# One joint norm for the last two quads of heads, sums by ScalarE, and the attention transposes of batch 0 moved within pair 11

**Profile.** How to read it: one execution, slowest core, us unless ns; L and a number is a source line. 1 busy time by engine, 2 the same in 40 slices (tenths; PEclk the granted TensorE clock), 3 DMA queues, 4 the chain that set the end, 5 groups by cost and what they waited for, 6 DMA issues and landing times.

```text
span 88.3 us, 2083 instructions
## 1 busy us (share of the span) xinstructions
PE 77.0 (87%) x694; PEld 41.8 (47%) x696; DVE 66.4 (75%) x160; ACT 57.7 (65%) x120; POOL 44.2 (50%) x116
## 2 busy tenths in 40 slices
PE   4949599779799999999999999879898899999920
PEld 1238575233234342543425344234254698989910
DVE  3288579999999999898997779974634791558681
ACT  0053467466977779588997889897974664299200
POOL 6670888854576775666744631448200060722240
PEclk9999999999999999999999999999999999999999
DMA  1987999665626249062199970000000000000101
GB/s 28 290 271 146 317 395 195 123 133 112 122 59 119 59 58 121 14 119 59 33 132 252 369 288 9 0 0 0 0 0 7 0 0 0 0 4 0 33 30 59
DMA packets 14090, 8.74 MB, mean 99 GB/s; under 512 B 11648, under 2 KB 12672, under 8 KB 14080
## 3 DMA queue, kind: packets, MB, share of 16 engines
q1 hardware_dynamic: 13504, 8.02, 39.5%
q10 hardware_dynamic: 576, 0.60, 2.3%
HBM read 5.60 MB, written 0.26 MB: 66 GB/s over the span
## 4 chain that ended last, share of the span: by engine, by line
PE 54%; DVE 23%; ACT 8%; issue 6%; DMA 3%; POOL 2%; POOLq 1%; ACTq 0%; DVEq 0%
PE bankV L1014 12%; DVE nmax L674 12%; PE bankB L1002 9%; PE T L926 7%; PE pairA L977 5%; PE pairA L1063 5%; ACT pr L473 4%; DMA xs<-x_in 3%; PE pairA L1014 2%; PE bankB L1078 2%; PE pairA L1078 2%; PE bankV L1078 2%; ACT oT L428 2%; PE bankB L918 2%; PE bankB L1063 2%
## 5 line engine op out<-in xcount | busy, mean ns | idle before, releaser
L674 DVE TENSOR_REDUCE nmax<-pairA 128x2 f32<-128x1024 f32 x32 | 38.3, 1222 | 4.0 <-PE pairA L977 3.5
L473 ACT ACTIVATE pr<-bankB 128x512 f32<-128x512 f32 x64 | 35.0, 597 | 6.9 <-PE bankB L1002 6.3
L1002 PE MATMUL bankB<-qB,kT 64*128 64x256 bf16 x128 | 21.0, 272 | 1.3 <-ACT pr L473 1.1
L1014 PE MATMUL bankV<-pr,vx 128*9 128x256 f32 x224 | 17.3, 381 | 0.4 <-ACT oT L428 0.4
L977 PE MATMUL pairA<-kT,qT 64*128 64x512 bf16 x64 | 16.6, 379 | 0.6 <-DMA kT<-kst 0.5
L1002 PEld LDWEIGHTS bankB<-qB,kT 64*128 64x128 bf16 x128 | 7.2, 94 | 11.3 <-issue 4.0
L322 POOL TENSOR_TENSOR rstd<-veps,half 128x2 f32<-128x2 f32 (+1 forms) x8 | 5.0, 627 | 13.5 <-DVE veps L612 8.4
L346 POOL CAST qst<-nmax 128x4 bf16<-128x4 f32 x14 | 2.8, 201 | 15.0 <-DVE nmax L674 15.0
L530 ACT ACTIVATE pr<-pairA,b1e 128x256 f32<-128x256 f32 x12 | 5.3, 465 | 2.4 <-PE pairA L1063 2.4
L1063 PE MATMUL pairA<-h2T,w1e 128*128 128x256 f32 x24 | 6.6, 384 | 0.0
L1014 PEld LDWEIGHTS bankV<-pr,vx 128*9 128x9 f32 x224 | 3.4, 88 | 6.1 <-issue 5.9
(11 more groups left out here) (155 smaller groups left out, 133.0 us busy)
## 6 DMA issues: line engine op xcount, KB each, us to landing
w1s<-w_in SPq DMA_DIRECT2D x4, 512.0 KB, 6.9
w2s<-w_in SPq DMA_DIRECT2D x4, 512.0 KB, 6.1
cT<-ctx_in SPq DMA_DIRECT2D x2, 256.0 KB, 4.2
w<-w_in ACTq DMA_DIRECT2D x2, 128.0 KB, 3.0
xs<-x_in SPq DMA_DIRECT2D x1, 256.0 KB, 3.0
out_dram<-yo SPq DMA_DIRECT2D x4, 64.0 KB, 1.6
row<-rows_in ACTq DMA_DIRECT2D x1, 197.0 KB, 3.8
row<-rows_in ACTq DMA_DIRECT2D x1, 128.0 KB, 4.3
```

Of the source, the lines that this page charges most:

```text
L473: nc.scalar.activation(pr[:, q % 2, (i % 2) * 2 + j, 2 * half_:2 * half_ + 2, :], bankB[k % 2][:, :].rearrange("p (t s) -> p t s", t=2), A ...
L674: nc.vector.reduce_max(nmax[:, i, t, :], pairA[c % PAIRS][:, :, :], axis=AX.X, negate=True).then_inc(a_read, 1)
L1002: last = nc.tensor.matmul(bankB[c % 2][:, t * S:(t + 1) * S], kT[rows, i, kt * P:(kt + 1) * P], qB[rows, i % RING, :], start=True, stop=True)
L1014: last = nc.tensor.matmul(bank[32 * n:32 * n + DK + 1, first:first + S], vx[:, b * KT + kt, 4 * quad + n, :], pr[:, q % 2, n, kt, :], star ...
```

**Timings so far.**

| what | before |
|---|---|
| measured time, three runs | 89.84, 90.09, 91.31 us |
| the profiled execution: its time, its span | 90.3 us, 88.3 us |
| TensorE busy | 77.0 us (87%) |
| VectorE busy | 66.4 us (75%) |
| ScalarE busy | 57.7 us (65%) |
| GpSimd busy | 44.2 us (50%) |
| chain that ended last | PE 54%, DVE 23%, ACT 8%, issue 6% |
| granted TensorE clock, all 40 slices | 9 (of tenths of full speed; 9 is 90% or more) |

**Computes.**

```python
# B, S, D = 2, 256, 128; context 512 rows; 16 heads of 8; 8 experts of width 512, top 2
x = x + tanh(g_xattn) * attention(layernorm(x), ctx, ctx, Wq, bq, Wk, bk, Wv, bv, Wo, bo)
h2 = layernorm(x)
rw = softmax(h2.mean(axis=1) @ Wr + br)        # one routing for each batch element
w, e = top_k(rw, 2); w = softmax(w)
y = h2 + sum(w[s] * (gelu(h2 @ W1[e[s]] + b1[e[s]]) @ W2[e[s]] + b2[e[s]]) for s in range(2))
out = x + tanh(g_ffn) * (layernorm(y) * gamma + beta)
```

**Patch.** The norms of quads 6 and 7 become one (`O`, 3); its first two transposes run ahead of up matmul 0, the other two behind it. ScalarE copies quad 6's output and sums from the values' bank for it, VectorE quad 7's. The matmul on zeros ahead of the last values is gone. The attention transposes of batch 0 go behind the last second-pass scores of pair 11, with ScalarE's copy between that pair's third and fourth exponentials. The first layer of batch 0's second expert is picked by ScalarE instead of VectorE. The routing shares of batch 0 are computed ahead of the joint norm, one small operation of the routing is folded into another, and TensorE's order in the tail and two steps of GpSimd's are changed.

```diff
-EARLY = {11: ("attnT", 0), 14: ("router", 0)}
+EARLY = {14: ("router", 0)}
+MIDDLE = {11: ("attnT", 0)}
 LATE = {6: ("O", 0), 10: ("O", 1), 11: ("proj", 0), 13: ("h2T", 0), 14: ("O", 2)}
 T0_ORDER = [("hT", 1)] + [("stack", _i) for _i in range(GROUP)] + [("bvo", 0), ("max", 0)]
 for _i in range(UNITS):
     T0_ORDER += [EARLY[_i]] if _i in EARLY else []
     T0_ORDER += [("max", _i + 1)] if _i + 1 < UNITS else []
+    T0_ORDER += [MIDDLE[_i]] if _i in MIDDLE else []
     T0_ORDER += [LATE[_i]] if _i in LATE else []
-T0_ORDER += [("Oq", 6), ("Oq", 7), ("attnT", 1), ("proj", 1), ("h2T", 1), ("router", 1)]
-O_ORDER = [("O", 0), ("O", 1), ("O", 2), ("Oq", 6), ("Oq", 7)]
+T0_ORDER += [("O", 3), ("attnT", 1), ("proj", 1), ("h2T", 1), ("router", 1)]
...
                 what, n = name
-                before = O_ORDER.index(name) - 1
-                if what == "O":
+                if n > 0:
+                    act.wait_ge(t0_filled, uses_up_to(T0_ORDER, ("O", n - 1)))
+                if n < 3:
                     act.wait_ge(pv_done, 2 * n + 2)
-                    if before >= 0:
-                        act.wait_ge(t0_filled, uses_up_to(T0_ORDER, O_ORDER[before]))
                     act_copy(oT[:, :, :], bankV[:, :].rearrange("p (n s) -> p n s", n=2)).then_inc(oT_ready, 1)
                 else:
-                    act.wait_ge(pv_done, n + 1)
-                    act.wait_ge(t0_filled, uses_up_to(T0_ORDER, ("O", 2)))
-                    act_copy(oT[:, n % 2, :], bankV[:, 0:S]).then_inc(oT_ready, 1)
+                    act.wait_ge(pv_done, QUADS - 1)
+                    act_copy(oT[:, 0, :], bankV[:, 0:S]).then_inc(oT_ready, 1)
...
-            def pick_up_last(experts):
+            def pick_up_last(b, experts):
 
                 act.wait_ge(ld_w1, 16 * PIECES)
                 act.wait_ge(ld_col, 16)
                 e = experts[1]
-                act_copy(w1e[:, 1, 1, 0:P], w1s[:, bass.ds(e * F, P)]).then_inc(w1e_last, 1)
-                act_copy(b1e[:, 1, 1, :], col[:, bass.ds(e * FT, FT)]).then_inc(w1e_last, 1)
-                act_copy(w1e[:, 1, 1, P:F], w1s[:, bass.ds(e * F + P, F - P)]).then_inc(w1e_last, 1)
+                act_copy(w1e[:, b, 1, 0:P], w1s[:, bass.ds(e * F, P)]).then_inc(w1e_last[b], 1)
+                act_copy(b1e[:, b, 1, :], col[:, bass.ds(e * FT, FT)]).then_inc(w1e_last[b], 1)
+                act_copy(w1e[:, b, 1, P:F], w1s[:, bass.ds(e * F + P, F - P)]).then_inc(w1e_last[b], 1)
...
             for i in range(UNITS):
                 exps(i, 0)
-                if EARLY.get(i) == ("attnT", 0):
-                    attnT_copy(0)
                 exps(i, 1)
                 if ACT_FROM <= i + 1 < UNITS:
                     qB_copy(i + 1)
                 exps(i, 2)
+                if MIDDLE.get(i) == ("attnT", 0):
+                    attnT_copy(0)
                 exps(i, 3)
                 if i % 4 == 1 and 5 <= i < UNITS - 2:
                     o_copy(("O", (i - 5) // 4))
                 if i == UNITS - 1:
-                    o_copy(("Oq", 6))
+                    o_copy(("O", 3))
...
+            pick_up_last(0, experts)
             gelu(0, 0)
+            pick_down(0, 0, experts)
             gelu(0, 1)
-            pick_down(0, 0, experts)
             gelu(0, 2)
             gelu(0, 3)
+            pick_down(0, 1, experts)
             gelu(0, 4)
-            pick_down(0, 1, experts)
             gelu(0, 5)
             gelu(0, 6)
             h2T_copy(1)
             gelu(0, 7)
             experts = load_experts(1)
-            pick_up_last(experts)
+            pick_up_last(1, experts)
...
-                link(nc.vector.max(largest[:, b, 0, :], rt[:, b, 0, :]))
-
-                nc.vector.tensor_scalar(rt[:, b, 1, :], rt[:, b, 0, :], largest[:, b, 0, 0:1], SMALLEST_LOG,
+                link(nc.vector.max(zin[:, b, 1, :], zin[:, b, 0, :]))
+                nc.vector.tensor_scalar(zcut[:, b, :, :], zin[:, b, :, :], zin[:, b, 1, 0:1], SMALLEST_LOG,
                                         ALU.subtract, ALU.max).then_inc(z_ready, 1)
-                link(nc.vector.tensor_scalar(largest[:, b, 1, :], largest[:, b, 0, :], largest[:, b, 0, 0:1],
-                                             SMALLEST_LOG, ALU.subtract, ALU.max))
-
                 dve.wait_ge(z_ready, 2 * b + 1)
-                nc.vector.max_index(idx[:, b, :], largest[:, b, 1, :], rt[:, b, 1, :]).then_inc(idx_ready, 1)
+                nc.vector.max_index(idx[:, b, :], zcut[:, b, 1, :], zcut[:, b, 0, :]).then_inc(idx_ready, 1)
...
             route_top(0)
-            pick_up(0, 1)
+            load_expert(0, 1)
             last_o_copy()
-            o_sums(("Oq", 6))
-            o_norm(("Oq", 6))
-            o_sums(("Oq", 7))
-            o_norm(("Oq", 7))
+            route_shares(0)
+            o_sums(("O", 3))
+            o_norm(("O", 3))
             last_attnT_copy()
-            route_shares(0)
             residual(1)
...
+                if name == ("O", 3):
+                    for m in range(2):
+                        if m == 0:
+                            pe.wait_ge(oT_ready, 4)
+                        else:
+                            up(0, 0)
+                            pe.wait_ge(oT_last, 1)
+                        for t in range(QT):
+                            last = nc.tensor.transpose(T0[:, (2 * t + m) * P:(2 * t + m + 1) * P],
+                                                       oT[:, m, t * P:(t + 1) * P], ident[:, :])
+                    last.then_inc(t0_filled, 1)
...
                 scores_b(i, 3)
+                if i in MIDDLE:
+                    small(MIDDLE[i])
                 if q >= 0:
                     values(q, r + 1)
                 if i in LATE:
                     small(LATE[i])
 
             pe.wait_ge(a_read, PAIRS * UNITS)
-            nc.tensor.matmul(lastV[:, :], zeros[:, 0:P], zeros[:, :], start=True, stop=True)
             for kt in range(KT):
                 values(QUADS - 1, kt)
-            small(("Oq", 6))
-            up(0, 0)
-            small(("Oq", 7))
+            small(("O", 3))
             up(0, 1)
+            up(0, 2)
             small(("attnT", 1))
-            up(0, 2)
+            up(0, 3)
             small(("proj", 1))
-            up(0, 3)
             for n in range(3):
                 down(0, n)
                 up(0, n + 4)
-            add_base(0)
             small(("h2T", 1))
             down(0, 3)
+            up(0, 7)
             small(("router", 1))
-            up(0, 7)
+            add_base(0)
             down(0, 4)
...
             output_base(0)
             router_powers(0)
             norm_power(B + 1)
+            router_powers(1)
             output_base(1)
-            router_powers(1)
```

More of the change, by code:

```diff
@@ L145, in build @@
         rt = sb("rt", [P, B, 8, E])
+        zin = sb("zin", [P, B, 2, E])
+        zcut = sb("zcut", [P, B, 2, E])
         top = sb("top", [P, B, E])
-        largest = sb("largest", [P, B, 2, E])
         idx = sb("idx", [P, B, E], u32)
@@ L183, in build @@
         k_transposed, q_transposed = sem("k_transposed"), sem("q_transposed")
-        w1e_last = sem("w1e_last")
+        w1e_last = [sem(f"w1e_last{n}") for n in range(B)]
         x2_ready = sem("x2_ready")
@@ L372, in router_powers @@
                 pool.wait_ge(z_ready, 2 * b + 1)
-                power(euler[:, :], rt[:, b, 1, :], rt[:, b, 2, :], ez_ready)
+                power(euler[:, :], zcut[:, b, 0, :], rt[:, b, 2, :], ez_ready)
                 pool.wait_ge(z_ready, 2 * b + 2)
@@ L525, in gelu @@
                 act.wait_ge(up_done, 2 * FT * b + n + 1)
[L526 to L529, removed]
+                if n == FT:
+                    act.wait_ge(w1e_last[b], 2)
+                elif n == 0:
+                    act.wait_ge(w1e_ready, 3 * (b + 1))
                 nc.scalar.activation(hid[:, b, n, :], upBank[n % 4][:, 0:S], ACT.Gelu,
@@ L699, in o_view @@
                 what, n = name
[L700 to L704, removed]
+                width = 8
+                o = T0[:, :].rearrange("p (t h c) -> p t h c", t=QT, c=32)
+                sums = rs[:, n * QT * width:(n + 1) * QT * width].rearrange("p (t h) -> p t h", t=QT)
+                b, column = n // 2, 64 * (n % 2)
                 target = attn[:, b * QT:(b + 1) * QT, column:column + width * DK]
@@ L716, in o_norm @@
                 o, sums, target, width = o_view(name)
-                dve.wait_ge(rs_ready, O_ORDER.index(name) + 1)
+                dve.wait_ge(rs_ready, name[1] + 1)
                 nc.vector.tensor_tensor(target, o[:, :, :, 0:DK],
@@ L743, in route_logits @@
                 dve.wait_ge(ld_rest, 16)
-                nc.vector.scalar_tensor_tensor(rt[:, b, 0, :], T0[:, 0:E], 1.0 / S, br,
+                nc.vector.scalar_tensor_tensor(zin[:, b, 0, :], T0[:, 0:E], 1.0 / S, br,
                                                ALU.mult, ALU.add).then_inc(t0_read, 1)
@@ L1024, in small @@
```

(10 more changed lines are left out.)

**Estimate beforehand.** It took a busy TensorE in pair 11 and a dependent chain from last values to router in the tail as bounds; pair 11 counted zero, the tail's 0.5 us stayed, 0.5 to 0.6 off 90.09: 89.5 us, range 88.8 to 90.1.

**After the run.** New time over old: 0.9885, so faster.

| | before | after |
|---|---|---|
| median of 18 runs each | 90.28 us | 89.19 us |
| lowest, highest | 89.84, 91.50 us | 88.86, 91.29 us |
| profiled execution: time, span | 90.3, 88.3 us | 90.1, 88.0 us |
| ratio, 95% interval | | 0.9885, 0.9854 to 0.9916 |

The change saves about 1.0 us of 90.28 (1.15%; 0.8 to 1.3 us by the interval). The spans of the 18 runs after fall into two groups, 86.8 to 87.1 us (12 runs) and 87.8 to 88.0 (6 runs); the profiled one is of the second. It lost its microsecond in the first 18 us, in code that the change does not touch, and so the two profiles can't be compared by their starts.

What follows compares the result with a forecast made beforehand.

Steps and rivals of the forecast that it cites:

- forecast gain of 0.5 at the second layer norm's transposes: Tail: batch 1's norm transposes start near 72.6 instead of about 73.1 us, the router's matmul near 73.7 instead of 74.18.
- the last values end about 0.2 us earlier: Tail: without the matmul on zeros ahead of them, the last values end about 0.2 us earlier.
- zero, at best 0.1 us: Pair 11: the same 0.44 us of TensorE work moves from first to second half; counted as zero, at best 0.1 us.
- The second layer norm was forecast to end 0.36 us earlier: Batch 1's norm in the tail: its end at 72.90 us moves only by the 0.36 gained at the attention transposes.
- only a part of a round: Joint norm: one round, waiting for up matmul 0, puts the attention transposes at 67.42 us against 67.78, a gain of 0.36.
- earlier shares would start the down matmuls sooner and leave TensorE dry ahead of the second norm: Tail: first down matmuls start about 1.2 us earlier; most is lost, as TensorE runs dry before batch 1's norm.
- the remark that the base's matmuls had held these transposes: Tail of the kernel before: the base's matmuls held the transposes of batch 1's norm until about 73.1 us.
- The feared way to a slower kernel: ScalarE: attention copy delays pair 11's last exponentials and projection, weight copies precede first GELU; both biting, 90.6 us; slower by over 2%: 0.04.

**Why the prediction was right in direction and range, and its gain too small.**

**What the change gained, and by what.** The time fell from 90.28 to 89.19 us, 1.0 us by the ratio 0.9885 (0.9854 to 0.9916). Followed in the traces from pair 10's first exponentials to the first statistics of batch 1's last layer norm, the way took 38.09 us before and 36.70 after, 1.39 less, which is also what the spans of many executions lost (88.3 to 86.9 us). The main cause is that TensorE no longer waits, or makes others wait, at three places of one dependent chain. 0.67 us comes ahead of the last values: 0.24 from pair 11 and 0.43 from the matmul on zeros. Another 0.82 comes between the last values and the copy of the second layer norm's transposes. There the norm ends sooner, and the matmuls that add batch 0's base (0.55 us) no longer stand between it and its transposes. 0.10 is given back behind them. With the three small parts alone put on the kernel before (the attention transposes moved, no matmul on zeros, GpSimd's addition later), 0.58 of the 1.39 was there; the joint norm and the new order of the tail brought the other 0.81.

**The forecast** was 89.5 us, 0.6 under the 90.09 then known, with 88.8 to 90.1 as range and 0.90 on a change within 2%. Time, direction and range held. The time came within 0.31 us partly by luck: 90.09 was a median of three executions and lay 0.19 under the median of 18, which hid a part of the missing gain. The gain was under-sized in three terms. Put in at 0.24, 0.43 and 0.41 us where 0, 0.2 and 0 stood, they lift the forecast gain of 0.5 at the second layer norm's transposes to about 1.4; 1.49 was measured at their copy.

**The matmul on zeros** was priced at 0.2 us; it costs 0.43. With it put back alone, the last values started 0.42 us later and the end came 0.44 later. The step that failed is "the last values end about 0.2 us earlier": that is its streaming time alone (a second such matmul on zeros adds 0.22 us to a first). Its own weight load, and the first of those behind it, stood exposed as well; how the other 0.2 divides between them is not shown. Without it the next weights were loaded beside matmuls in flight.

**Pair 11** was counted as "zero, at best 0.1 us", on the ground that TensorE is nearly always busy there and the work only changes its place. With the move undone alone, 0.24 us came back. Work that changes its place takes its waits along: in the first half the transposes waited 0.2 us for a norm that had just begun, and the next transposes into the shared bank, which the copy was reading, came 0.08 us later behind the values. In the second half neither delay was there.

**GpSimd's order** was in the diff and had no term at all. The second layer norm was forecast to end 0.36 us earlier; it ended 1.34 earlier on the same way (27.31 to 25.97 us), and 0.41 of that is one VectorE operation that took 742 ns beside GpSimd's addition and 328 without it. With the addition back in its old place alone, the operation took 740 ns and the transposes' copy came 0.41 us later, but the end only 0.28: in its new place the addition lengthens another VectorE operation, a share of batch 1's routing, from 160 to 290 ns. The duration of 1.00 us for two operations, where batch 0's same two took 0.59, stood in the trace of before, and no term was made of it.

**What held.** The joint norm was forecast to be worth only a part of a round, since its second transposes wait for up matmul 0: 0.36 us with the 0.2 of the zeros in it, so 0.16 by itself. Between the traces of the kernel after and of the kernel before with the three small parts it measured 0.16, though these two differ in more than the norm; with the norm split again and the shares in its gap, 0.25. That earlier shares would start the down matmuls sooner and leave TensorE dry ahead of the second norm held too: the first of them started 1.6 us earlier (1.2 was forecast, with less gained ahead of it), and TensorE's loads sat idle for 0.84 us ahead of the norm's transposes. So did the remark that the base's matmuls had held these transposes. With the shares late and the base's matmuls first again, the norm ended at the same moment and its transposes were copied 0.56 us later, the time of the base's matmuls. Which of the two orders matters no run shows; by the traces either one alone would have cost next to nothing. Only with TensorE's queue out of the way could the faster norm count: on the kernel before with the three small parts, the same 0.41 us of norm brought nothing, since TensorE came to the transposes 0.64 us behind the norm's end.

**The feared way to a slower kernel** did not come about. ScalarE's attention copy put pair 11's fourth exponentials 0.90 us behind the start of its third, where it was 0.50 before, but pair 12's were not held by it: the projection followed the values by 0.55 us (51.53 to 52.08), as it did before (50.81 to 51.36); and the expert's weights that it now copies were done by 67.16 us with the first GELU starting at 67.06, ahead of any matmul that wanted them.

Two parts of the change had no run of their own. Without its copies of an expert's weights, VectorE waited 2.33 us for the last values instead of 1.42, so nothing was gained there. From the copy of the second layer norm's transposes to the search for the experts' indices, where one small operation was folded into another, the way took 1.75 us instead of 1.84.

The single undoings sum to more than the whole. Undone one at a time from the new kernel, the moved attention transposes, the matmul on zeros, GpSimd's order, the joint norm and the two orders of the tail (these two together) cost 0.24, 0.44, 0.28, 0.27 and 0.57 us, 1.80 together, against 1.39 gained. TensorE's queue and the norm's chain meet at one point, and either alone holds it.

**What to carry to other kernels.**

Price each moved operation by what it waits for and what it keeps others from at its old and its new place; equal busy time is no ground for zero. Compare the duration of an operation with its twin elsewhere in the same trace: a VectorE operation at twice its twin's time, beside a GpSimd one, is a wait in disguise; move the GpSimd work, and look at what it falls on next. Where two chains meet at one point, make a term for each and take the later one, and expect that neither repair shows alone. Undo moved orders one at a time: two that are undone together can cover for each other.

**What the runs showed that was not expected.**

A block on VectorE shows as a longer duration, not as idle time before the instruction: 328 became 740 ns for a 128x128 operation, and 160 became 290 ns for one on a single element per partition.

The first 18 us come in two lengths. Windows of before (first) and of after (second), over the same 3 us (columns: window, its length, busy time and instructions of PE, PEld, DVE, ACT, POOL, granted clock, DMA share, GB/s):

```profile
7.40:10.40 3.00, 2.26 (x18) 1.87 (x16) 2.57 (x8) 1.35 (x4) 1.33 (x5) 1.00 0.89 228
```

```profile
7.40:10.40 3.00, 3.00 (x16) 3.00 (x15) 1.81 (x5) 1.18 (x4) 0.42 (x2) 1.00 0.89 282
```

TensorE needed more time for fewer matmuls, and its weight loads filled the window, while the granted clock reads 1.00 in both. Pair 10's first exponentials started at 45.6 us in the traces of before and of two experiments, and at 46.5 to 46.6 in those of after and of four experiments; no run tried what decides between the two. The spans of both kernels fall into two groups 1.0 us apart, so it is not the change. This microsecond is as large as the whole gain, and a comparison of two single executions could have shown anything between none of it and twice it.
